# Evacuating the scan's summed tiles with ScalarE, and adding the other direction's sum on TensorE

## The chip, the cores and the metric

The kernel runs on one core of a Trainium2 chip. The metric is device time in microseconds (us) of one execution; the median of several runs counts. A core has TensorE (matmuls, which write into PSUM), VectorE, ScalarE, GpSimd (POOL in the profile) and SyncE (SP, which only issues transfers here). They run side by side, each through its own list of instructions in order, and wait for one another through semaphores.

## The reference, cut to what matters

An image batch of 8 x 96 x 48 x 48 goes through two residual blocks. The first holds a selective scan in four directions over the L = 2304 pixels, for 192 channels with 16 states each; the second is a channel-split attention with 8 heads. What the change touches is the sum over states and over directions:

```python
def step(h, xs_t):
    d_t, u_t, B_t, C_t = xs_t
    dA = jnp.exp(d_t[..., None] * A)
    h = h * dA + (d_t * u_t)[..., None] * B_t[:, :, None, :]
    y = jnp.einsum('bkdn,bkn->bkd', h, C_t)
    return (h, y)
...
ys = ys[:, 0:2] + ys[:, 2:4, :, ::-1]
y = ys[:, 0] + ys[:, 1].reshape(Bb, Dd, Ww, Hh).transpose(0, 1, 3, 2).reshape(Bb, Dd, L)
...
attn = jax.nn.softmax(jnp.einsum('bhnd,bhmd->bhnm', q, k) * SCALE, axis=-1)
```

All data are float32, and L is the same 2304 for the attention's pixels.

## The kernel before

The eight batch items go one after another. For each, a stage `directions` runs the scans, and a stage `back` does the rest (norms, projections, convolutions, the preparation of the attention). The attention of one batch item runs inside the scan stage of the next, so the scan stage of batch 0 has no attention in it, and after the scan stage of batch 7 an attention of its own follows. In the scan stage of batch 0 some TensorE work of the next item's first convolutions takes the place of the attention.

Inside the scan stage, `kk` counts the K = 4 directions in the order 0, 2, 1, 3, so that an odd `kk` is the reverse of the even `kk` before it. A direction has NS = 3 stretches (`q`), 12 in a batch; a stretch has BODY = 24 steps (`t`). A step is one third (768 pixels) of a tile `T` of 8 channels x 16 states on 128 partitions, so SPT = 3 steps make a tile, a stretch has 8 tiles, a direction 24, and the whole run 768. What each engine does in step t, in this order:

- **ScalarE**: the decay, an Exp of 128x768 (L1260); exponentials of the attention's scores, 2 to 4 a step, each 128x384 out of PSUM (L1273); in some steps parts of the next direction's preparation (`job_stage`, L1114 to L1122) or of the softmax's end (`leftover`).
- **TensorE**: the broadcast of u in two matmuls (L1831, L1832), which must wait for the scan of step t - 2, because there are two PSUM slots for u; where t % 3 is 2 or 0, two parts of the sum over states (`sum_tile`, L1844); scores (L1924); the product with v (L1856). A score needs one of two PSUM banks (`SCAN_RING = 2`), that is, an exponential of ScalarE two scores before. Single jobs of the next direction (L1873, L1877) and the softmax's denominators (L1862, in step 3) and projections (L1866, step 8) stand in between.
- **VectorE**: the product with B in place in PSUM (`mult_b`, L1479), which waits for the broadcast; where t % 3 = 0, the evacuation of a summed tile (`y_evacuate`); then the scan (`scan_chunk`, L1500), which waits for the decay and for its own product.
- **GpSimd**: the product with C into `hc` (L1038), which the sums read, and the jobs' additions.
- **SP**: loads of delta for later steps, each behind the scan that frees its buffer, and, in steps 5 to 8 of a stretch after an odd direction, the stores of finished parts of `y_acc`.

The sum of a tile is 16 matmuls in four parts i = 0 to 3, each with four matmuls for the four quadrants of PSUM bank BANK_Y; parts 0 and 1 stand in the step with t % 3 = 2 after the tile, parts 2 and 3 in the next one (t % 3 = 0). Part 0 waits until the tile before is evacuated (semaphore `y_ev`), and part 3 marks the tile as summed (`hc_used`). The evacuation in the step where parts 2 and 3 are issued is

```python
dve.wait_ge(s["hc_used"], kidx * NT + q * (2 * TG) + (T + 1))
dst = y_acc[:, bass.ds(q * (2 * TG * YP) + T * YP, YP)]
if add:
    dve.tensor_tensor(dst, bank(BANK_Y, n=YP), dst, ALU.add).then_inc(s["y_ev"], 1)
else:
    dve.tensor_copy(dst, bank(BANK_Y, n=YP)).then_inc(s["y_ev"], 1)
```

with `add` set for odd `kk`: the reverse direction is added to the one that lies in `y_acc`. The tile has 128 partitions and YP = 144 columns. The last two tiles of a batch are evacuated after `front_sums`, which takes statistics of the next image on VectorE. The order of everything is written out by hand (`SCORES_AT`, `JOB_START`): steps 2, 3, 7, 8, 13 and 14 of a stretch, where the jobs stand, have two scores, steps 17 to 22 four, the others three.

Of the kernel before, what the change touches and what calls it, by code (L numbers as in the profile page):

```python
# [142 lines left out]
def build(nc, NB, a, out):  # L143
    ctx = ExitStack()
    with ctx:
# [27 lines left out]
        ident = sb("ident", [C, C])  # L173
# [909 lines left out]
        def _(act):  # L1083
# [11 lines left out]

            def job_stage(kidx, k, q, j, name, bk, first):
# [143 lines left out]
            def stretch(b, kk, q, first, ab, more, scan=True):  # L1240
# [14 lines left out]
                for t in range(BODY):  # L1255
                    if scan:
                        n = kidx * DSTEPS + q * BODY + t
                        act.wait_ge(delta_loaded[t % RD], ((kidx * NS + q) * (BODY // RD) + (t // RD + 1)) * 16)
                        apart(act)
                        act.activation(da_ring[t % RD], da_ring[t % RD], ACT.Exp,  # L1260
                                       scale=a_cols[:, bass.ds(q * (2 * TG) + (k * NG * TG + t // SPT), 1)])\
                            .then_inc(s["da_ready"], 1)
                    if att and not att_first:
                        leftover(f, t, slots["den", 0], slots["proj", 0])
# [45 lines left out]
            def directions(b, ab, more, fb):  # L1310
                act.preload_act_table_set(LN_EXP_TABLES)
                for kk in range(K):
                    stretches(act, lambda q, first: stretch(b, kk, q, first, ab, more))
                act.wait_ge(s["y_ev"], (b + 1) * K * NT)
# [85 lines left out]
        def _(dve):  # L1400
# [100 lines left out]

            def y_evacuate(kidx, q, T, add, parts_of=None):

                if parts_of is not None:
                    dve.wait_ge(s["q_stored"], (parts_of + 1) * 48)

                dve.wait_ge(s["hc_used"], kidx * NT + q * (2 * TG) + (T + 1))
                dst = y_acc[:, bass.ds(q * (2 * TG * YP) + T * YP, YP)]
                if add:
                    dve.tensor_tensor(dst, bank(BANK_Y, n=YP), dst, ALU.add).then_inc(s["y_ev"], 1)  # L1510
                else:
                    dve.tensor_copy(dst, bank(BANK_Y, n=YP)).then_inc(s["y_ev"], 1)

# [6 lines left out]
            def stretch(b, kk, q, first, ab, more, scan=True):  # L1520
# [3 lines left out]
                for t in range(BODY):  # L1524
                    if scan:
                        mult_b(kidx, kk, q, t, first)
                        if kk == 2 and t == 2 * SPT:

                            dve.wait_ge(y_stored[q], b * 512 + 256)
                        if t % SPT == 0 and not (first and kk == 0 and t < 2 * SPT):  # L1530
                            T = t // SPT - 2
                            if first and T < 0:

                                y_evacuate(kidx - 1, NS - 1, T + 2 * TG, (kk - 1) % 2)
                            else:
                                y_evacuate(kidx, q, T, kk % 2,
                                           ab if kk == 0 and first and t == 2 * SPT else None)
# [27 lines left out]
            def directions(b, ab, more, fb):  # L1565
                for kk in range(K):
# [4 lines left out]
                    if kk + 1 == K:  # L1571
                        for T in (2 * TG - 2, 2 * TG - 1):
                            y_evacuate(kidx, NS - 1, T, kk % 2)
# [117 lines left out]
        def _(pe):  # L1691
# [189 lines left out]
            def stretch(b, kk, q, first, ab, more, scan=True):  # L1881
# [49 lines left out]
                def sum_part(t, n):  # L1931

                    T, i = (t // SPT - 1, n) if t % SPT else (t // SPT - 2, 2 + n)
                    if T >= 0:
                        sum_tile(kidx, q, T, i, first and kk == 0)
                    elif not first:
                        sum_tile(kidx, q - 1, T + 2 * TG, i)
                    elif kk:
                        sum_tile(kidx - 1, NS - 1, T + 2 * TG, i)
# [67 lines left out]
            def directions(b, ab, more, fb):  # L2007
                for kk in range(K):
                    stretches(pe, lambda q, first: stretch(b, kk, q, first, ab, more))
                for n in range(8 * TG - 6, 8 * TG):  # L2010
                    sum_tile(b * K + K - 1, NS - 1, n // 4, n % 4)
                last_leftover(ab, fb)

            def back(b, fb):
# [79 lines left out]
                for j in range(5):  # L2094
                    for m in range(4 * j, min(4 * j + 4, MB)):
                        col = (m % 4) * C
                        ins = pe.transpose(ps[:, 5 - j, col:col + C], qkv[2][:, m * 128:(m + 1) * 128],
                                           ident[:, :])
# [85 lines left out]
```

## Time and profile before

| | |
|---|---|
| three runs | 9732.62, 9754.21, 9758.53 us; median 9754.21 |
| profiled execution | span 9740.8 us |
| busy in the span | TensorE 7944.9 us (82%), VectorE 7310.0 (75%), ScalarE 6412.8 (66%), GpSimd 6059.2 (62%) |
| mean granted clock of TensorE | 0.823 |
| transfers | 158 GB/s on the mean |

The profile is one execution. Busy time is the sum of an engine's instructions; TensorE's matmuls are pipelined and their ends are modelled, so its busy share is not a share of its peak, and the distance between the starts of two matmuls says more than their length. "Idle before" of a group of instructions is time in which the engine had nothing running just ahead of them, with the line that ended it.

### The profile page before, as it was taken

The numbers are of one execution on the slowest core, as the hardware profiler recorded it, in microseconds if no ns is written. First come the engines' busy times: TensorE is split into PE (matmuls) and PEld (weight loads), VectorE is DVE, ScalarE is ACT, GpSimd is POOL, SyncE is SP. The second block draws the span as 40 slices with busy tenths as digits, with TensorE's granted clock in tenths as the row PEclk, the third lists the DMA queues.
The fourth block names the chain that finished last, engine by engine and source line by source line (L and its number), as shares of the span: only waits on it lengthen the run. The fifth ranks groups of instructions, "written<-read, shape, count | busy, mean of one in ns | idle before, by whom it ended". The sixth has DMA issues, their size and how long they took to land.

```text
span 9740.8 us, 176695 instructions
## 1 busy us (share of the span) xinstructions
PE 7944.9 (82%) x54736; PEld 2565.6 (26%) x54736; DVE 7310.0 (75%) x6576; ACT 6412.8 (66%) x11830; POOL 6059.2 (62%) x4450
## 2 busy tenths in 40 slices
PE   5687679898798977888688987989878894988668
PEld 2222222222222232222222222222222221222222
DVE  1899759896599947998488965999669895999620
ACT  2344358784687836886477855878468783877478
POOL 0788538883588825887278853888358782887310
PEclk7565579997898978988789977989789895999789
DMA  2566436663466625666166643666346652665310
GB/s 81 187 199 209 142 103 192 203 198 93 145 199 205 189 64 186 197 198 186 60 189 202 197 140 102 198 205 197 91 155 197 197 182 87 195 203 185 93 28 21
DMA packets 767150, 1534.78 MB, mean 158 GB/s; under 512 B 85304, under 2 KB 411428, under 8 KB 757232
## 3 DMA queue, kind: packets, MB, share of 16 engines
q1 hardware_dynamic: 761584, 1520.71, 49.1%
q8 instruction: 471, 7.72, 0.3%
q14 instruction: 487, 3.99, 0.1%
q10 hardware_dynamic: 4608, 2.36, 0.1%
HBM read 1270.29 MB, written 252.44 MB: 156 GB/s over the span
## 4 chain that ended last, share of the span: by engine, by line
PE 36%; DVE 21%; issue 19%; ACT 8%; DMA 7%; POOL 4%; SPq 4%; ACTq 1%; DVEq 0%; POOLq 0%
PE ps L1924 6%; DVE rings L1500 6%; PE ps L1856 6%; DVE ps L1479 5%; PE ps L1844 5%; DVE job_buf L1500 5%; PE ps L1790 5%; ACT probs_buf L1273 3%; PE ps L1831 2%; DMA job_u<-u_scratch 2%; POOL hc_buf L1038 2%; PE ps L2042 1%; PE ps L2041 1%; DMA st_buf<-delta_scratch 1%; PE ps L2072 1%
## 5 line engine op out<-in xcount | busy, mean ns | idle before, releaser
L1273 ACT ACTIVATE probs_buf<-ps 128x384 f32<-128x384 f32 x6912 | 3113.3, 490 | 851.1 <-PE ps L1924 796.0
L1038 POOL TENSOR_TENSOR hc_buf<-rings,rep 128x768 f32<-128x768 f32 x1152 | 2092.5, 1816 | 1067.6 <-DVE rings L1500 856.6
L1924 PE MATMUL ps<-qp_buf,kp_buf 108*128 108x384 bf16 x6912 | 2217.3, 348 | 547.4 <-ACT probs_buf L1273 220.5
L1038 POOL TENSOR_TENSOR hc_buf<-job_buf,rep 128x768 f32<-128x768 f32 x1152 | 2092.4, 1816 | 773.2 <-DVE job_buf L1500 769.9
L1479 DVE TENSOR_TENSOR ps<-ps,rep 128x768 f32<-128x768 f32 x2304 | 2174.7, 944 | 270.5 <-PE ps L1832 268.3
L1856 PE MATMUL ps<-probs_buf,v_buf 128*13 128x384 f32 x13824 | 1573.5, 530 | 27.3 <-ACT probs_buf L1273 16.6
L1844 PE MATMUL ps<-hc_buf,sum_states 128*32 128x144 f32 x24576 | 1538.4, 335 | 43.5 <-DVE y_acc L1510 33.5
L1500 DVE TENSOR_TENSOR_SCAN job_buf<-rings,ps 128x768 f32<-128x768 f32 x768 | 1368.1, 1781 | 65.3 <-ACT rings L1260 12.1
L1831 PE MATMUL ps<-st_buf,pick_channel 96*128 96x512 bf16 x2304 | 1001.8, 435 | 476.3 <-DVE rings L1500 174.0
L1924 PEld LDWEIGHTS ps<-qp_buf,kp_buf 108*128 108x128 bf16 x6912 | 631.5, 97 | 2757.9 <-ACT probs_buf L1273 1885.4
L1260 ACT ACTIVATE st_buf<-st_buf,a_cols 128x768 f32<-128x768 f32 x1152 | 1069.3, 930 | 212.3 <-DMA st_buf<-delta_scratch 211.5
L1260 ACT ACTIVATE rings<-rings,a_cols 128x768 f32<-128x768 f32 x1152 | 1062.5, 927 | 35.3 <-DMA rings<-delta_scratch 35.0
L1844 PEld LDWEIGHTS ps<-hc_buf,sum_states 128*32 128x32 f32 x24576 | 556.6, 118 | 999.5 <-issue 929.9
L1500 DVE TENSOR_TENSOR_SCAN rings<-st_buf,job_buf,ps 128x768 f32<-128x768 f32 x384 | 696.5, 1814 | 58.6 <-ACT st_buf L1260 6.2
L1500 DVE TENSOR_TENSOR_SCAN rings<-rings,job_buf,ps 128x768 f32<-128x768 f32 x384 | 696.3, 1813 | 51.4 <-DVE ps L1479 1.0
L1500 DVE TENSOR_TENSOR_SCAN job_buf<-st_buf,rings,ps 128x768 f32<-128x768 f32 x384 | 695.7, 1812 | 45.1 <-POOL hc_buf L1038 2.7
L1832 PE MATMUL ps<-st_buf,pick_channel 96*128 96x256 bf16 x2304 | 699.9, 304 | 0.0
L1500 DVE TENSOR_TENSOR_SCAN rings<-st_buf,ps 128x768 f32<-128x768 f32 x384 | 672.5, 1751 | 7.0 <-issue 3.1
L344 POOL TENSOR_TENSOR rep<-rep,job_buf 96x1152 f32<-96x1152 f32 x128 | 333.2, 2621 | 465.4 <-ACT job_buf L328 465.4
L1831 PEld LDWEIGHTS ps<-st_buf,pick_channel 96*128 96x128 bf16 x2304 | 228.0, 99 | 1070.0 <-issue 420.8
L1009 POOL TENSOR_TENSOR att_buf<-att_buf 128x384 f32<-128x384 f32 x96 | 95.9, 999 | 445.8 <-ACT att_buf L1287 445.8
L1649 DVE TENSOR_SCALAR y_acc<-ps 96x1152 f32<-96x1152 f32 x32 | 43.3, 1354 | 433.8 <-PE ps L2086 433.8
(196 smaller groups left out, 8098.1 us busy)
## 6 DMA issues: line engine op xcount, KB each, us to landing
st_buf<-delta_scratch SPq DMA_DIRECT2D x1152, 384.0 KB
rings<-delta_scratch SPq DMA_DIRECT2D x1152, 384.0 KB
part_scratch<-job_buf SPq DMA_DIRECT2D x1152, 72.0 KB, 3.8
st_buf<-part_scratch SPq DMA_DIRECT2D x192, 432.0 KB, 7.0
rep<-xd_scratch SPq DMA_DIRECT2D x192, 384.0 KB
job_u<-u_scratch SPq DMA_DIRECT2D x192, 192.0 KB
delta_scratch<-job_buf SPq DMA_DIRECT2D x192, 192.0 KB, 6.3
qp_buf<-qk_scratch SPq DMA_DIRECT2D x864, 36.0 KB
```

The costliest lines, as they stand in the source:

```text
L344: pool.tensor_tensor(dst, dst, tmp[i % 3], ALU.add).then_inc(s["tap_added"], 1)
L1038: pool.tensor_tensor(hc[tile % 2][:, chunk(kk, v)], h_ring[t % 2], rep_third(1, kk, v), ALU.mult).then_inc(s["hc_ready"], 1)
L1260: act.activation(da_ring[t % RD], da_ring[t % RD], ACT.Exp, scale=a_cols[:, bass.ds(q * (2 * TG) + (k * NG * TG + t // SPT), 1)])\
L1273: act.activation(probs[(m % 2) * HG + h], bank(slots["score", p]), ACT.Exp, scale=SCALE)\
L1479: dve.tensor_tensor(u_slot(t), u_slot(t), rep_third(0, kk, t % SPT), ALU.mult)\
L1500: dve.tensor_tensor_scan(o, d0, d1, init, ALU.mult, ALU.add).then_inc(s["h_ready"], 1)
L1790: ins = pe.matmul(square(bank(2 + i, p)), conv_w[i][:, tap * p:(tap + 1) * p], window(pads[i][:, :], tap, 8), start=(tap == 0), stop=(tap ...
L1831: pe.matmul(u_slot(t, 0, 512), pick(t), src[:, 0:512], start=True, stop=True)
L1832: pe.matmul(u_slot(t, 512, SC), pick(t), src[:, 512:SC], start=True, stop=True).then_inc(s["ubc"], 1)
L1844: ins = pe.matmul(ps[32 * j:32 * j + 32, BANK_Y, 0:YP], sum_states[:, 32 * i:32 * i + 32], hc[T % 2][:, col:col + YP], start=(i == 0), sto ...
L1856: ins = pe.matmul(ps[32 * h:32 * h + 13, BANK_PV, 0:PC], v_cols[:, m * HEADS + hg * HG + h, :], probs[(m % 2) * HG + h], start=(m == 0), s ...
L1924: pe.matmul(bank(slots["score", p]), k_parts[:, h, m * 128:(m + 1) * 128], q_ring[:, (kk * NS + q) % 2, h, :], start=True, stop=True).then ...
```

## The change

ScalarE gets the function `y_evacuate`, always as a copy, and calls it where t % 3 = 1, behind the decay of that step, one step later than VectorE did. VectorE loses it. Where the direction is the second of a pair (`kk` odd), TensorE opens the tile's sum with an identity matmul that puts what lies in `y_acc` into the bank, and the sums then start without clearing the bank. For that the constant `ident` grows from 96x96 to 128x128, and the transposes that used it take a slice.

```diff
+            def y_evacuate(kidx, q, T, parts_of=None):
+
+                if parts_of is not None:
+                    act.wait_ge(s["q_stored"], (parts_of + 1) * 48)
+                act.wait_ge(s["hc_used"], kidx * NT + q * (2 * TG) + (T + 1))
+                act.copy(y_acc[:, bass.ds(q * (2 * TG * YP) + T * YP, YP)], bank(BANK_Y, n=YP)).then_inc(s["y_ev"], 1)
...
                         act.activation(da_ring[t % RD], da_ring[t % RD], ACT.Exp,
                                        scale=a_cols[:, bass.ds(q * (2 * TG) + (k * NG * TG + t // SPT), 1)])\
                             .then_inc(s["da_ready"], 1)
+                        if kk == 2 and t == 2 * SPT + 1:
+
+                            act.wait_ge(y_stored[q], b * 512 + 256)
+                        if t % SPT == 1 and not (first and kk == 0 and t < 2 * SPT):
+                            T = t // SPT - 2
+                            if first and T < 0:
+                                y_evacuate(kidx - 1, NS - 1, T + 2 * TG)
+                            else:
+                                y_evacuate(kidx, q, T, ab if kk == 0 and first and T == 0 else None)
...
                     stretches(act, lambda q, first: stretch(b, kk, q, first, ab, more))
+                for T in (2 * TG - 2, 2 * TG - 1):
+                    y_evacuate(b * K + K - 1, NS - 1, T)
                 act.wait_ge(s["y_ev"], (b + 1) * K * NT)
...
                     if scan:
                         mult_b(kidx, kk, q, t, first)
-                        if kk == 2 and t == 2 * SPT:
-
-                            dve.wait_ge(y_stored[q], b * 512 + 256)
-                        if t % SPT == 0 and not (first and kk == 0 and t < 2 * SPT):
-                            T = t // SPT - 2
-                            if first and T < 0:
-
-                                y_evacuate(kidx - 1, NS - 1, T + 2 * TG, (kk - 1) % 2)
-                            else:
-                                y_evacuate(kidx, q, T, kk % 2,
-                                           ab if kk == 0 and first and t == 2 * SPT else None)
...
-            def sum_tile(kidx, q, T, i, first=False):
+            def sum_tile(kidx, q, T, i, add, first=False):
...
                         pe.wait_ge(s["y_ev"], kidx * NT + q * (2 * TG) + T)
+                    if add:
+                        pe.matmul(bank(BANK_Y, n=YP), ident[:, :], y_acc[:, bass.ds(q * (2 * TG * YP) + T * YP, YP)],
+                                  start=True, stop=False)
                 for j in range(4):
                     col = (4 * j + i) * YP
                     ins = pe.matmul(ps[32 * j:32 * j + 32, BANK_Y, 0:YP], sum_states[:, 32 * i:32 * i + 32],
-                                    hc[T % 2][:, col:col + YP], start=(i == 0), stop=(i == 3))
+                                    hc[T % 2][:, col:col + YP], start=(i == 0 and not add), stop=(i == 3))
```

## Rows read from the trace of the kernel before

**Rows 1.** Windows: the scan stage of batch 1, each engine's busy us, clock, transfers.

```profile
1393.00:2263.00 870.00, 770.36 (x6340) 233.60 (x6338) 786.67 (x684) 688.57 (x1326) 703.03 (x526) 0.89 0.60 193
```

**Rows 2.** Timeline of VectorE in batch 1, a tile: start, length, line, operation.

```profile
1675.19 1.75 DVE L1500 TENSOR_TENSOR_SCAN rings<-st_buf,ps 128x768 f32<-128x768 f32 x1
...
1677.93 1.81 DVE L1500 TENSOR_TENSOR_SCAN job_buf<-st_buf,rings,ps 128x768 f32<-128x768 f32 x1
...
1680.74 1.81 DVE L1500 TENSOR_TENSOR_SCAN rings<-st_buf,job_buf,ps 128x768 f32<-128x768 f32 x1
...
1683.32 0.30 DVE L1510 TENSOR_TENSOR y_acc<-ps,y_acc 128x144 f32<-128x144 f32 x1
1683.54 1.75 DVE L1500 TENSOR_TENSOR_SCAN job_buf<-rings,ps 128x768 f32<-128x768 f32 x1
```

**Rows 3.** Groups of VectorE in the run: busy us, mean ns, idle before, releasers.

```profile
L1512 DVE COPY y_acc<-ps 128x144 f32<-128x144 f32 x384 | 115.4, 300 | 110.2 <-PE ps L1844 105.1
L1510 DVE TENSOR_TENSOR y_acc<-ps,y_acc 128x144 f32<-128x144 f32 x384 | 115.0, 299 | 88.5 <-PE ps L1844 84.5
```

**Rows 4.** Timeline of TensorE in the same tile.

```profile
1674.81 0.38 PE L1831 MATMUL ps<-st_buf,pick_channel 96*128 96x512 bf16 x1
...
1676.97 0.71 PE L1924 MATMUL ps<-qp_buf,kp_buf 108*128 108x384 bf16 x2
1677.52 0.38 PE L1831 MATMUL ps<-st_buf,pick_channel 96*128 96x512 bf16 x1
...
1683.18 0.38 PE L1831 MATMUL ps<-st_buf,pick_channel 96*128 96x512 bf16 x1
```

**Rows 5.** Timeline of ScalarE in the same tile, in brackets idle time before and releaser.

```profile
1675.60 0.94 ACT L1260 ACTIVATE st_buf<-st_buf,a_cols 128x768 f32<-128x768 f32 x1
1676.43 1.79 ACT L1273 ACTIVATE probs_buf<-ps 128x384 f32<-128x384 f32 x4
1678.11 0.93 ACT L1260 ACTIVATE st_buf<-st_buf,a_cols 128x768 f32<-128x768 f32 x1
...
1680.39 0.87 ACT L1273 ACTIVATE probs_buf<-ps 128x384 f32<-128x384 f32 x2 [0.55 <-PE ps L1924]
```

**Rows 6.** Groups of TensorE in the whole run.

```profile
L1844 PE MATMUL ps<-hc_buf,sum_states 128*32 128x144 f32 x24576 | 1538.4, 335 | 43.5 <-DVE y_acc L1510 33.5 <-POOL hc_buf L1038 10.0
L1831 PE MATMUL ps<-st_buf,pick_channel 96*128 96x512 bf16 x2304 | 1001.8, 435 | 476.3 <-DVE rings L1500 174.0 <-DVE job_buf L1500 118.7 <-issue 81.6
...
L1877 PE MATMUL ps<-job_d,dt_proj_b 12*64 12x384 f32 x384 | 96.3, 580 | 82.7 <-DMA job_u<-u_scratch 81.6 <-ACT probs_buf L1273 0.9
```

**Rows 7.** Groups of TensorE in the scan stage of batch 0 (261 to 1111).

```profile
L1831 PE MATMUL ps<-st_buf,pick_channel 96*128 96x512 bf16 x288 | 165.7, 575 | 244.5 <-DVE rings L1500 101.0 <-DVE job_buf L1500 95.5 <-DMA st_buf<-part_scratch 47.1
```

**Rows 8.** Groups of TensorE in the first stretch of batch 1 (1393 to 1475).

```profile
L1831 PE MATMUL ps<-st_buf,pick_channel 96*128 96x512 bf16 x24 | 11.8, 490 | 23.3 <-DVE v_buf L1666 15.8 <-DVE rings L1500 5.1 <-DVE job_buf L1500 2.3
```

**Rows 9.** Timeline of VectorE in batch 1, steps 3 and 4 of a stretch.

```profile
1701.45 0.31 DVE L1510 TENSOR_TENSOR y_acc<-ps,y_acc 128x144 f32<-128x144 f32 x1 [1.13 <-PE ps L1844]
...
1703.33 0.94 DVE L1479 TENSOR_TENSOR ps<-ps,rep 128x768 f32<-128x768 f32 x1
```

**Rows 10.** Timeline of TensorE in the same two steps.

```profile
1702.68 0.27 PE L1832 MATMUL ps<-st_buf,pick_channel 96*128 96x256 bf16 x1
```

**Rows 11.** Groups of ScalarE in the whole run.

```profile
L1273 ACT ACTIVATE probs_buf<-ps 128x384 f32<-128x384 f32 x6912 | 3113.3, 490 | 851.1 <-PE ps L1924 796.0
...
L1238 ACT COPY xd_stage<-ps 128x384 f32<-128x384 f32 x54 | 25.4, 471 | 29.6 <-PE ps L1743 14.9 <-PE ps L1761 7.0 <-PE ps L1803 3.8
...
L1189 ACT COPY pad_a<-ps 128x480 f32<-128x480 f32 (+1 forms) x42 | 23.2, 552 | 18.9 <-PE ps L1777 18.5
```

**Rows 12.** The chain that ended last, before batch 0's scan: start, us, work.

```profile
50.20 12.01 PE ps L1790 x36
```

**Rows 13.** Timeline of TensorE in step 7 of the same stretch: a lone pair.

```profile
1710.84 0.91 PE L1873 MATMUL ps<-job_d,dt_proj_a 12*128 12x384 f32 x2
1711.68 0.34 PE L1924 MATMUL ps<-qp_buf,kp_buf 108*128 108x384 bf16 x1
```

More of the change, by code:

```diff
@@ L172, in build @@
         head_ones = sb("head_ones", [C, C])
-        ident = sb("ident", [C, C])
+        ident = sb("ident", [128, 128])
         pick_den = sb("pick_den", [128, 128])
@@ L1500, in scan_chunk @@
                 dve.tensor_tensor_scan(o, d0, d1, init, ALU.mult, ALU.add).then_inc(s["h_ready"], 1)
[L1502 to L1510, printed above, removed]
-                else:
-                    dve.tensor_copy(dst, bank(BANK_Y, n=YP)).then_inc(s["y_ev"], 1)
             def leftover(f, t):
@@ L1526, in stretch @@
                         mult_b(kidx, kk, q, t, first)
-                        if kk == 2 and t == 2 * SPT:
-                            dve.wait_ge(y_stored[q], b * 512 + 256)
-                        if t % SPT == 0 and not (first and kk == 0 and t < 2 * SPT):
-                            T = t // SPT - 2
-                            if first and T < 0:
-                                y_evacuate(kidx - 1, NS - 1, T + 2 * TG, (kk - 1) % 2)
-                            else:
-                                y_evacuate(kidx, q, T, kk % 2,
-                                           ab if kk == 0 and first and t == 2 * SPT else None)
                     if att and not att_first:
@@ L1570, in directions @@
                         front_sums(fb)
-                    if kk + 1 == K:
-                        for T in (2 * TG - 2, 2 * TG - 1):
-                            y_evacuate(kidx, NS - 1, T, kk % 2)
                 if ab is not None:
@@ L1934, in sum_part @@
                     if T >= 0:
-                        sum_tile(kidx, q, T, i, first and kk == 0)
+                        sum_tile(kidx, q, T, i, kk % 2, first and kk == 0)
                     elif not first:
-                        sum_tile(kidx, q - 1, T + 2 * TG, i)
+                        sum_tile(kidx, q - 1, T + 2 * TG, i, kk % 2)
                     elif kk:
-                        sum_tile(kidx - 1, NS - 1, T + 2 * TG, i)
+                        sum_tile(kidx - 1, NS - 1, T + 2 * TG, i, (kk - 1) % 2)
                 def next_job(j):
@@ L2010, in directions @@
                 for n in range(8 * TG - 6, 8 * TG):
-                    sum_tile(b * K + K - 1, NS - 1, n // 4, n % 4)
+                    sum_tile(b * K + K - 1, NS - 1, n // 4, n % 4, 1)
                 last_leftover(ab, fb)
@@ L2097, in back @@
                         ins = pe.transpose(ps[:, 5 - j, col:col + C], qkv[2][:, m * 128:(m + 1) * 128],
-                                           ident[:, :])
+                                           ident[0:C, 0:C])
                     ins.then_inc(s["v_tr"], 1)
@@ L2169 @@
     arrays["head_ones"] = np.kron(np.eye(HEADS), np.ones((HD, HD))).astype(f32)
-    arrays["ident"] = np.eye(C, dtype=f32)
+    arrays["ident"] = np.eye(128, dtype=f32)
     den = np.zeros((128, 128), f32)
```

## The prediction

> **What bounds the kernel now.** I read the windows first, then three timelines of the same few microseconds, one for each engine, then what each engine waited for. The row of one middle batch [rows 1] shows VectorE busy for 786.67 of 870 us (90%), TensorE for 770.36 (89%), ScalarE for 688.57 (79%). By that VectorE looks like the engine to relieve. The timelines say otherwise.
>
> VectorE's step is one multiply of L1479 and one scan. The reader is to see two distances between scans [rows 2]. From 1677.93 to 1680.74 there is no evacuation: 2.81 us. From 1680.74 to 1683.54 there is one, of 0.30 us at 1683.32: 2.80 us. The scan has to wait for the end of the multiply ahead of it, and the evacuation fits into that wait. So the 0.30 us themselves are worth nothing; only what VectorE waits ahead of the evacuation can be: 110.2 + 88.5 = 198.7 us in the whole run [rows 3].
>
> Now TensorE in the same tile [rows 4]. Broadcasts of L1831 open its steps, at 1674.81, at 1677.52 and, after one that isn't shown, at 1683.18: 8.37 us for the three steps of a tile. VectorE's tile, from 1675.19 to 1683.54 [rows 2], takes 8.35. Both are as fast as each other, and the question is who waits for whom. ScalarE [rows 5] starts the decay at 1675.60, four score exponentials at 1676.43 and the next decay at 1678.11, without a gap. TensorE's last two scores of that step start at 1676.97 [rows 4], as the first exponential ends (1676.43 + 0.49), for they need its bank; the next broadcast follows them. One step on, ScalarE has a gap of 0.55 us at 1680.39, which a score of TensorE ends. So the two go hand in hand through two score banks: in a step with t % 3 = 1, which has no sums, ScalarE is full and TensorE waits for it; in the other two it is the other way round. This ring sets the pace in the seven batches with attention. TensorE's waits bear it out: its broadcasts waited 174.0 + 118.7 = 292.7 us for scans in the whole run [rows 6], of which 101.0 + 95.5 = 196.5 lie in the first batch, which has no attention [rows 7]. That leaves 96.2 us in seven batches, 1.1 us for each of their 84 stretches, which take some 70 us; and about 7.4 us of it per batch (5.1 + 2.3) lie in the first stretch alone [rows 8].
>
> **Removed from VectorE.** 768 evacuations: 0, hidden as above; without that cover 768 x 0.30 = 230 us. Their waits: a long one comes back at step 3 of a stretch. There [rows 9] the evacuation waited 1.13 us, to 1701.45, and the next multiply started at 1703.33. That multiply needs the broadcast whose second half ran from 1702.68 for 0.27 us, to 1702.95 [rows 10]. Without the wait VectorE would be 1.13 us earlier and then stand still for the broadcast: 0.38 us are won and 0.75 come back one line further on. Even the 0.38 stay only if the ring is no later for the rest of the stretch. As it sets the pace, I take 0 for the waits; the bounds are 0 and 198.7.
>
> **Added to ScalarE.** One copy of 128x144 a tile, behind the decay of a step with t % 3 = 1, where ScalarE is full, and ahead of the exponentials that TensorE waits for. Its wait for the sums costs nothing: they are issued ahead of the last scores of the step before, whose exponentials ScalarE has done by then. Price: its copies out of PSUM take 552 ns for 480 columns and 471 for 384 [rows 11], 0.84 ns a column, so 471 - 240 x 0.84 = 269 ns for 144. Four exponentials in a row took 1.79 us [rows 5] and one alone takes 0.49 [rows 11], so (1.79 - 0.49) / 3 = 0.43 each, 0.06 less than alone: a copy in the row delays by 0.21 us. Bounds: 0, if the gap of 0.55 us in the next step takes it in, and 0.31, without overlap and with 0.04 for the wait. I take 0.21, as the rows show no gap at this place: 672 tiles in seven batches x 0.21 = 141 us. Queued behind it are the step's exponentials and the next decay. The decay of 1675.60 serves the scan of 1677.93 and ends 1.4 us before it, so VectorE doesn't feel 0.21 us directly.
>
> **Added to TensorE.** Where kk is odd, half of the tiles, an identity matmul of 144 columns in f32, two passes, ahead of the tile's first sum, in a step with t % 3 = 2, where TensorE is full. The trace has no such operation. From below: dense f32 passes of 384 columns with 128 weight columns go at 12.01 / 36 = 0.334 us [rows 12], 0.87 ns a column, so 2 x 0.125 = 0.25 us, the weights loaded out of sight. From above: a lone f32 pair (L1873), also with 128 weight columns, held TensorE from 1710.84 to 1711.68, 0.84 us [rows 13]. Without 240 columns in each of its two passes (2 x 0.209) 0.42 are left, and I take that, since this pair stands among scores as the new one would. 336 tiles x 0.42 = 141 us (84 to 282).
>
> The other edits (sums that start without a clear, a wider constant, sliced transposes) add no instruction: 0. In the first batch ScalarE has no scores, and TensorE waited 196.5 us for scans [rows 7]: 48 identity matmuls, even at 0.84, are 40 us under that cover: 0, and 40 without it. The evacuation's flag, one step later, is asked for by the sums of t % 3 = 2, which stand behind scores that need later exponentials: no new wait. The y stores on SP ask for it at step 5, behind a load that waits for a later scan: 0.
>
> **Sum.** 141 + 141 = 282 us go into the ring. Taken back: TensorE's waits for scans vanish first. Of 96.2 us, 7 x 7.4 = 52 lie in first stretches, which can use 8 copies x 0.21 = 1.7 us each, 12 in all; so 96 - 52 + 12 = 56. L1877's matmuls waited 81.6 us for a transfer [rows 6]; a third, 27, I let take in what came late before it. At a batch's end the last sums waited for an evacuation that stood behind VectorE's statistics, 33.5 us [rows 6]; I count a quarter, 8, for POOL's last product would hold them nearly as long. 282 - 56 - 27 - 8 = 191 us. The profiled execution's span is 9740.8 us, 13 under the median of the runs, 9754.2, from which I count: 9754 + 191 = **9945 us**, 1.9% slower.
>
> **The rivals.** *VectorE is the bound after all*, and its 198.7 us of waits go for good: 9754 - 199 = 9555. For it speaks the highest busy share; against it, that TensorE hardly ever waits for a scan. The point that decides is whether the ring has 0.2 us of room in a tile. The Trainium skill, "Perfetto Trace Analysis", section "Identifying the Most-Contended Engine", has the engine with the highest occupancy (TensorE judged in another way) as the one to optimize first; by that rule it is VectorE, and a change that takes work from it should pay. The trace speaks against the rule here with its 2.80 and 2.81 us. Chance 0.10.
> *Hidden after all*: a batch leaves ScalarE 870 - 689 = 181 us idle and TensorE 100, and these take in 96 x 0.21 = 20 and 48 x 0.42 = 20: 9754, or up to 30 less by kept waits. Against it: the idle time doesn't lie in the steps that get the work. Chance 0.12.
> *Dearer*: 0.84 for the pair and 0.31 for the copy: 672 x 0.31 + 336 x 0.84 - 91 = 399, so 10153. The granted clock is 0.89 here [rows 1]; should it sink with the new waits, each matmul of the ring costs more as well. Chance 0.08.
> The forecast has 0.70. Its own range goes from half of the copies taken in and the pair at 0.25 (71 + 84 - 91 = 64, so 9818) to a copy at 0.31 and a pair at 0.63, halfway to the dearest (208 + 212 - 91 = 329, so 10083).
>
> **How the numbers follow.** 0.3%, 29 us, is about what a measurement can tell from no change. Faster is the first rival, 0.10; same is the second, 0.12; slower are the forecast and the third, 0.78. The range of 9745 to 10080 leaves out the faster case and the dearest.
>
> **What would show it.** y_acc evacuations on ScalarE, 768, near 270 ns; VectorE's scans still 2.8 us apart where nothing is late. Broadcasts of the tile read above 8.6 us after one another where kk is even and 9.0 where it is odd, against 8.37. VectorE's waits for L1832 grow, TensorE's waits for scans shrink in the batches with attention, and the 870 us of such a batch grow by 27. The first batch stays within 5 us. I am wrong if the even tiles stay at 8.37, for then ScalarE had room, or if the stage gets shorter, for then VectorE was the bound.

## The result, and the profile after

The changed kernel takes 9811.78 us (median of 4 runs, 9784.64 to 9824.99), the kernel before beside it 9743.42 us (4 runs, 9730.92 to 9758.53). The ratio is 1.0064, 95% interval 1.0043 to 1.0085: 0.64% slower, some 62 us. The direction was forecast, the size was not: 1.9% and 191 us stood in the prediction. The profiled execution has a span of 9820.4 us against 9740.8. Three single runs, one each of e4, of e7 and of the kernel before (beside e9 to e11), lie far above the others of their kernel and are in no median here.

First the windows over the scan stages of the changed kernel, for batches 1 and 7 and the sum over all seven batches with attention (stretch and its length, then busy us and instructions of TensorE, its weight loads, VectorE, ScalarE and POOL, the granted clock, transfers):

```profile
1387.00:2264.00 877.00, 763.89 (x6434) 248.81 (x6432) 774.28 (x588) 707.30 (x1421) 702.92 (x526) 0.91 0.61 191
...
8316.00:9185.00 869.00, 753.07 (x6407) 239.31 (x6406) 771.90 (x587) 689.93 (x1385) 662.61 (x471) 0.92 0.59 184
sum 6138.00, PE 5371.34 PEld 1730.97 DVE 5417.31 ACT 4931.89 POOL 4879.37; mean PE 767.33 PEld 247.28 DVE 773.90 ACT 704.56 POOL 697.05
```

The same sum for the kernel before:

```profile
sum 6047.00, PE 5352.06 PEld 1618.77 DVE 5502.37 ACT 4801.49 POOL 4877.23; mean PE 764.58 PEld 231.25 DVE 786.05 ACT 685.93 POOL 696.75
```

The seven stages are 6138 - 6047 = 91 us longer, 13 us each on the mean where 27 were forecast. Batch 0 hardly moved (848.6 to 846.3 us from its first multiply to its last scan). VectorE has 85 us less work, ScalarE 130 more. TensorE got 672 matmuls there and yet is busy only 19 us longer, while its clock in batch 1 stands at 0.91 against 0.89 [rows 1]. For that last pair of numbers the prediction had no term.

The tile that was read before, the same stretch and the same steps. TensorE of the changed kernel first (start, length, line, operation, in brackets idle time and releaser):

```profile
1667.43 0.38 PE L1823 MATMUL ps<-st_buf,pick_channel 96*128 96x512 bf16 x1
...
1669.78 0.72 PE L1919 MATMUL ps<-qp_buf,kp_buf 108*128 108x384 bf16 x2 [0.28 <-ACT probs_buf L1289]
1670.33 0.38 PE L1823 MATMUL ps<-st_buf,pick_channel 96*128 96x512 bf16 x1
1670.55 0.27 PE L1824 MATMUL ps<-st_buf,pick_channel 96*128 96x256 bf16 x1
1670.66 0.41 PE L1835 MATMUL ps<-y_acc,ident 128*128 128x144 f32 x2
1671.00 0.45 PE L1839 MATMUL ps<-hc_buf,sum_states 128*32 128x144 f32 x8
...
1673.40 0.38 PE L1823 MATMUL ps<-st_buf,pick_channel 96*128 96x512 bf16 x1
1673.62 0.27 PE L1824 MATMUL ps<-st_buf,pick_channel 96*128 96x256 bf16 x1
1673.83 0.45 PE L1839 MATMUL ps<-hc_buf,sum_states 128*32 128x144 f32 x8
...
1676.23 0.38 PE L1823 MATMUL ps<-st_buf,pick_channel 96*128 96x512 bf16 x1
```

From 1667.43 to 1676.23 the three steps take 8.80 us, against 8.37 [rows 4]. In the step at 1670.33, with the pair, the sums begin 0.45 us after the broadcast's second half (1670.55 to 1671.00); in the next, without one, 0.21 (1673.62 to 1673.83). So the pair costs 0.24 us. The step at 1667.43 takes 2.90 where it took 2.71 [rows 4]. ScalarE shows why:

```profile
1668.23 0.94 ACT L1267 ACTIVATE st_buf<-st_buf,a_cols 128x768 f32<-128x768 f32 x1
1669.05 0.28 ACT L1101 COPY y_acc<-ps 128x144 f32<-128x144 f32 x1
1669.21 1.81 ACT L1289 ACTIVATE probs_buf<-ps 128x384 f32<-128x384 f32 x4
1670.92 0.93 ACT L1267 ACTIVATE st_buf<-st_buf,a_cols 128x768 f32<-128x768 f32 x1
```

From decay to decay it is 2.69 us (1668.23 to 1670.92), where it was 2.51 [rows 5]: the copy delays by 0.18 us, and TensorE's last scores wait 0.28 for it. VectorE has its scans at the old distance, 2.75, 2.80 and 2.81 us:

```profile
1668.01 1.75 DVE L1518 TENSOR_TENSOR_SCAN rings<-st_buf,ps 128x768 f32<-128x768 f32 x1
...
1670.76 1.81 DVE L1518 TENSOR_TENSOR_SCAN job_buf<-st_buf,rings,ps 128x768 f32<-128x768 f32 x1
...
1673.56 1.81 DVE L1518 TENSOR_TENSOR_SCAN rings<-st_buf,job_buf,ps 128x768 f32<-128x768 f32 x1
...
1676.37 1.75 DVE L1518 TENSOR_TENSOR_SCAN job_buf<-rings,ps 128x768 f32<-128x768 f32 x1
```

So VectorE's tile takes 8.36 us (1668.01 to 1676.37) while TensorE's takes 8.80. VectorE feels nothing here, because TensorE is ahead of it and loses some of its lead. The lead is the time from the end of a broadcast to the start of its multiply. On the mean of the 42 stretches of odd `kk` in batches 1 to 7 it is 0.59 us in step 23, where it was 1.88. VectorE pays later, in steps 3, 4, 6 and 9: there its multiplies wait 3.56 us a stretch for broadcasts instead of 0.67.

In a stretch whose kk is even there is no pair. TensorE's broadcasts of such a tile in batch 1, of the changed kernel:

```profile
1894.26 0.38 PE L1823 MATMUL ps<-st_buf,pick_channel 96*128 96x512 bf16 x1
...
1902.81 0.38 PE L1823 MATMUL ps<-st_buf,pick_channel 96*128 96x512 bf16 x1
```

That is 8.55 us for three steps, 0.18 more than 8.37.

These single tiles are typical. Taken from the start of one broadcast to the start of the next, steps 19 to 21 take on the mean of 42 stretches each 8.56 us where kk is even and 8.80 where it is odd, and 8.38 and 8.37 in the kernel before.

The groups of the changed kernel over the whole run, TensorE's and then ScalarE's and VectorE's (busy us, mean ns, idle time before them, releasers):

```profile
L1919 PE MATMUL ps<-qp_buf,kp_buf 108*128 108x384 bf16 x6912 | 2220.8, 348 | 677.3 <-ACT probs_buf L1289 351.5 <-ACT job_buf L1123 198.2 <-DMA kp_buf<-qk_scratch 67.5
...
L1839 PE MATMUL ps<-hc_buf,sum_states 128*32 128x144 f32 x24576 | 1528.1, 333 | 3.0 <-POOL hc_buf L1038 3.0
L1823 PE MATMUL ps<-st_buf,pick_channel 96*128 96x512 bf16 x2304 | 986.0, 428 | 422.6 <-DVE rings L1518 140.9 <-DVE job_buf L1518 109.0 <-issue 78.1
...
L1835 PE MATMUL ps<-y_acc,ident 128*128 128x144 f32 x768 | 181.0, 321 | 19.9 <-POOL hc_buf L1038 19.9
...
L1872 PE MATMUL ps<-job_d,dt_proj_b 12*64 12x384 f32 x384 | 93.0, 563 | 72.6 <-DMA job_u<-u_scratch 71.3 <-ACT probs_buf L1289 1.1
```

```profile
L1101 ACT COPY y_acc<-ps 128x144 f32<-128x144 f32 x768 | 208.0, 271 | 199.1 <-PE ps L1839 199.1
```

```profile
L1497 DVE TENSOR_TENSOR ps<-ps,rep 128x768 f32<-128x768 f32 x2304 | 2180.6, 946 | 524.3 <-PE ps L1824 522.4
```

And two of the kernel before that stood in no row ahead:

```profile
L1924 PE MATMUL ps<-qp_buf,kp_buf 108*128 108x384 bf16 x6912 | 2217.3, 348 | 547.4 <-ACT probs_buf L1273 220.5 <-ACT job_buf L1116 171.6 <-DMA kp_buf<-qk_scratch 66.4
```

```profile
L1479 DVE TENSOR_TENSOR ps<-ps,rep 128x768 f32<-128x768 f32 x2304 | 2174.7, 944 | 270.5 <-PE ps L1832 268.3
```

TensorE's scores wait 131 us longer for ScalarE's exponentials (220.5 to 351.5), about what the copies delay, 672 x 0.18 = 121; with the copy alone (e5 below) this wait is 347.5. VectorE's 198.7 us of waits ahead of its evacuations [rows 3] are gone, and its multiplies wait 254 us longer for a broadcast (268.3 to 522.4): the wait moved one line on. TensorE's waits for scans shrank from 292.7 [rows 6] to 140.9 + 109.0 = 249.9 us, and by 27 in the seven batches (batch 0 fell from 196.5 [rows 7] to 180.7).

So the trace shows 672 x 0.18 + 336 x 0.24 = 121 + 81 = 202 us put into the ring, 91 us of which the stages kept. What gave back the other 111 is what the experiments ask.

### The profile page after: what moved, and what is told of

Same layout as the page of the kernel before. It is cut to its first block, busy times and chain, and to the rows that moved or that the text cites. A ratio compares the mean times of both kernels' runs of the same rounds, so it can differ in the third digit from the quotient of the medians.

```text
span 9820.4 us, 178231 instructions
## 1 busy us (share of the span) xinstructions
PE 7977.0 (81%) x55504; PEld 2703.3 (28%) x55504; DVE 7208.3 (73%) x5808; ACT 6566.5 (67%) x12598; POOL 6062.1 (62%) x4450
## 4 chain that ended last, share of the span: by engine, by line
PE 46%; DVE 14%; issue 13%; ACT 13%; DMA 6%; SPq 4%; POOL 3%; ACTq 1%; DVEq 0%; POOLq 0%
PE ps L1919 10%; PE ps L1839 8%; PE ps L1851 8%; PE ps L1782 5%; ACT probs_buf L1289 4%; DVE ps L1497 4%; DVE rings L1518 3%; DVE job_buf L1518 3%; PE ps L1823 3%; DMA job_u<-u_scratch 2%; DMA st_buf<-delta_scratch 2%; PE ps L2037 1%; PE ps L2036 1%; POOL hc_buf L1038 1%; PE ps L1824 1%
## 5 line engine op out<-in xcount | busy, mean ns | idle before, releaser
L1919 PE MATMUL ps<-qp_buf,kp_buf 108*128 108x384 bf16 x6912 | 2220.8, 348 | 677.3 <-ACT probs_buf L1289 351.5
L1497 DVE TENSOR_TENSOR ps<-ps,rep 128x768 f32<-128x768 f32 x2304 | 2180.6, 946 | 524.3 <-PE ps L1824 522.4
L1851 PE MATMUL ps<-probs_buf,v_buf 128*13 128x384 f32 x13824 | 1550.1, 522 | 27.2 <-ACT probs_buf L1289 16.5
L1823 PE MATMUL ps<-st_buf,pick_channel 96*128 96x512 bf16 x2304 | 986.0, 428 | 422.6 <-DVE rings L1518 140.9
```

Of the source, the lines that this page charges most:

```text
L1497: dve.tensor_tensor(u_slot(t), u_slot(t), rep_third(0, kk, t % SPT), ALU.mult)\
L1823: pe.matmul(u_slot(t, 0, 512), pick(t), src[:, 0:512], start=True, stop=True)
L1851: ins = pe.matmul(ps[32 * h:32 * h + 13, BANK_PV, 0:PC], v_cols[:, m * HEADS + hg * HG + h, :], probs[(m % 2) * HG + h], start=(m == 0), s ...
L1919: pe.matmul(bank(slots["score", p]), k_parts[:, h, m * 128:(m + 1) * 128], q_ring[:, (kk * NS + q) % 2, h, :], start=True, stop=True).then ...
```

## The experiments

Theory A is the prediction's: the ring of TensorE and ScalarE sets the pace and VectorE's waits are worth nothing. Theory B: VectorE is the bound and its 199 us were won, but dearer additions took them back. Theories C and D came later. "Odd stretches" are those of odd `kk` in batches 1 to 7, 42 of them; "even stretches" are the other 42.

**e1, the pair alone.** The kernel before with the identity pair; VectorE keeps the evacuation, always as a copy.

```diff
-                if add:
-                    dve.tensor_tensor(dst, bank(BANK_Y, n=YP), dst, ALU.add).then_inc(s["y_ev"], 1)
-                else:
-                    dve.tensor_copy(dst, bank(BANK_Y, n=YP)).then_inc(s["y_ev"], 1)
+                dve.tensor_copy(dst, bank(BANK_Y, n=YP)).then_inc(s["y_ev"], 1)
...
+                    if add:
+                        pe.matmul(bank(BANK_Y, n=YP), ident[:, :], y_acc[...], start=True, stop=False)
```

> The identity matmul is kept, the evacuation goes back to VectorE at its old place, as a copy in every direction. Theory A (the ring of TensorE and ScalarE sets the pace, VectorE's waits are worth next to nothing): the pair delays a full step by 0.24 us, as the changed kernel's trace has it, 336 x 0.24 = 81 us, of which TensorE's waits for scans take in about half: 9743 + 40 = 9783 us, 9755 to 9815. Theory B (VectorE's 199 us of waits were won by the change and more than given back by the copy and the pair): no waits won, all of the pair paid, 9743 + 81 = 9824 us or more.

Measured: 9788.88 us, ratio 1.0038 (1.0024 to 1.0052), 42 us above 9747.14 for the kernel before. Theory A has it.

**e2, the copy in ScalarE's gap.** The changed kernel with the copy one step earlier, behind the second exponential of a step with t % 3 = 0.

```diff
-                        if t % SPT == 1 and not (first and kk == 0 and t < 2 * SPT):
-                            y_evacuate(...)
...
+                        if p == now[min(1, len(now) - 1)]:
+                            evacuate(t)        # acts where t % SPT == 0
```

> The changed kernel, with ScalarE's copy moved two exponentials on: behind the second exponential of the step with t % 3 = 0, where the row of the kernel before shows ScalarE idle for 0.38 to 0.55 us. The pair stays. Theory A: the copy costs nothing there, the 121 us of it (672 x 0.18) go, the pair's 81 are mostly taken in by the waits for scans: 9743 us, 9715 to 9775. Theory B: the waits of 199 us are won and only the pair is paid: 9743 - 199 + 81 = 9625 us.

Measured: 9783.29 us, 1.0039 (1.0023 to 1.0054). Theory B falls. Theory A missed as well: it had the copy free there, at 9715 to 9775 us.

**e3, the same without the pair,** and so without the addition of the two directions.

```diff
-                    if add:
+                    if False:
                         pe.matmul(bank(BANK_Y, n=YP), ident[:, :], y_acc[...], start=True, stop=False)
```

> As the run with the copy in the gap, without the identity matmul: the first direction's sums are overwritten by the second's, so the addition of the two is left out. No engine has more to do than before in a step where it is full, and VectorE has no evacuation at all: the most that this offloading can bring. Theory A: 9743 less 10 to 40, 9703 to 9733 us. Theory B: 9743 - 199 = 9544 us.

Measured: 9778.44 us, 1.0031 (1.0020 to 1.0043). VectorE is freed of every evacuation, TensorE gets nothing, and the kernel is slower by 31 us. None of VectorE's 199 us was won, nor the 14 to 44 that theory A allowed here. VectorE's multiplies now wait 482.9 us for broadcasts, 215 more than in the kernel before:

```profile
L1504 DVE TENSOR_TENSOR ps<-ps,rep 128x768 f32<-128x768 f32 x2304 | 2178.4, 946 | 484.1 <-PE ps L1831 482.9
```

In steps 18 to 23 the copy is indeed out of sight (TensorE's steps there are as before), but steps 4 and 5 of a stretch, where ScalarE also has its jobs, are 0.18 and 0.28 us longer; that the gap is full there is likely, but no row shows it. The Trainium skill, "Perfetto Trace Analysis", section "Identifying the Most-Contended Engine", would have one optimize the engine with the highest occupancy first. VectorE, at 90%, was relieved here, at the cost of copies on ScalarE, and the run disagrees with the rule.

**e4, the pair twice** in the changed kernel.

```diff
                         pe.matmul(bank(BANK_Y, n=YP), ident[:, :], y_acc[...], start=True, stop=False)
+                        pe.matmul(bank(BANK_Y, n=YP), ident[:, :], y_acc[...], start=True, stop=False)
```

> The changed kernel with the identity matmul issued twice; the second starts the bank afresh, so the result is the same. Theory A: the slack that took in part of the first pair is used up, so the second counts nearly in full, 336 x 0.24 = 81 us in the attention batches, and nothing in the first batch: 9812 + 80 = 9892 us, 9870 to 9915. Theory B: the same 81, so this run doesn't tell the two apart; it prices the pair. At the 0.42 us of the prediction it would be 9812 + 141 = 9953 us.

Measured: 9883.88 us, 1.0142 (1.0122 to 1.0162): 72 us above the changed kernel; 0.42 would have been 141. In the odd stretches steps 11, 17 and 20, which hold a pair and run at the full clock, are 0.25 us longer than in the changed kernel, so a second pair delays TensorE by that much.

**e5, the copy alone** at its changed place.

```diff
-                    if add:
+                    if False:
                         pe.matmul(bank(BANK_Y, n=YP), ident[:, :], y_acc[...], start=True, stop=False)
...
-                                    hc[T % 2][:, col:col + YP], start=(i == 0 and not add), stop=(i == 3))
+                                    hc[T % 2][:, col:col + YP], start=(i == 0), stop=(i == 3))
```

> The changed kernel without the identity pair; the addition of the two directions is left out, so VectorE is relieved of all evacuations and TensorE gets nothing. Theory A (the ring of TensorE and ScalarE sets the pace, and what is given back are TensorE's waits for scans) has 0.18 us for each of 672 copies, 121 us, less the 56 us of the prediction: 9812 us (9795 to 9830). If the prices of the two parts simply add, it is the changed kernel less what the pair alone cost (9812 - 42): 9770 us (9755 to 9785). Theory B (VectorE's waits are won) has it under 9700.

Measured: 9801.75 us, 1.0056 (1.0043 to 1.0069), in theory A's range. But the copy alone costs 52 us, the pair alone 42, both 62: on top of the copy the pair costs 10, where theory A would have it cost more there, not less. One number of the profiles went with it, the granted clock over the run: 0.823 before and 0.824 with the copy alone (e3, e5), but 0.828 to 0.832 wherever one pair was added (e1, e2, the changed kernel) and 0.842 in e4. Where it is low, the trace of the kernel before shows. TensorE in steps 13 and 14 of the stretch read above, and the window of step 14:

```profile
1657.45 0.86 PE L1877 MATMUL ps<-job_d,dt_proj_b 12*64 12x384 f32 x4
1658.24 0.34 PE L1924 MATMUL ps<-qp_buf,kp_buf 108*128 108x384 bf16 x1
1659.51 0.50 PE L1924 MATMUL ps<-qp_buf,kp_buf 108*128 108x384 bf16 x1 [0.94 <-ACT job_buf L1116]
1659.81 0.63 PE L1831 MATMUL ps<-st_buf,pick_channel 96*128 96x512 bf16 x1
...
1664.14 0.61 PE L1831 MATMUL ps<-st_buf,pick_channel 96*128 96x512 bf16 x1
```

```profile
1659.81:1664.14 4.33, 4.33 (x30) 0.91 (x28) 4.06 (x4) 3.10 (x7) 4.33 (x4) 0.50 0.71 209
```

**e6, the kernel before, filled.** **e7, filled at step 13 alone.** **e8, the changed kernel, filled as e6.**

```diff
+FILL = {1: 3, 4: 6, 7: 3, 13: 3}        # e7: {13: 3}
...
+                def filler(t):
+                    if not (scan and prev and t in FILL):
+                        return
+                    pe.wait_ge(s["y_ev"], kidx * NT + q * (2 * TG) + t // SPT - 1)
+                    for _ in range(FILL[t]):
+                        pe.matmul(ps[:, BANK_Y, YP:512], pick_channel[:, 0:128],
+                                  pick_channel[:, 0:512 - YP], start=True, stop=True)
...
+                    if len(now) == 2:
+                        filler(t)
                     for p in now[1:2]:
                         score(p)
...
                     for p in now[2:]:
+                        if p == now[-1]:
+                            filler(t)
                         score(p)
```

> The kernel before with idle TensorE time filled: 3, 6, 3 and 3 matmuls of 368 columns in bf16, whose result nobody reads, ahead of the last score of steps 1, 4, 7 and 13 of each of 77 stretches, where TensorE waited 0.87, 1.64, 0.91 and 0.96 us for ScalarE. Theory C: the granted clock falls to its lower level behind these waits, and what the change adds to TensorE was partly given back because it left fewer of them; then filling them keeps the clock up, steps 2, 3 and 14 get shorter by up to 1.5 us together and 1.1 us, and the time falls by 0.5 to 2.6 us a stretch: 9547 to 9709 us. Theory A, with matmuls of fixed price, has no change: 9747 us (9735 to 9775).

> The same with the filling of step 13 alone, the place where the trace shows the lower clock most often (0.59 in step 14). Theory C: step 14 falls from 4.0 us towards 2.9, 0.4 to 1.1 us in each of 77 stretches: 9662 to 9716 us. Theory A: 9747 us (9735 to 9765).

> The changed kernel with the same filling as in the first filled run. Theory C: where the clock is up in both kernels it has nothing to give back, and the change costs more than its 62 us: 110 to 200 us above the filled kernel before. Theory A: the distance stays at 62 us (45 to 80).

Measured: e6 9677.77 us, 0.9931 (0.9918 to 0.9944); e7 9738.06 us, 0.9990 (0.9981 to 1.0000); e8 9729.92 us, 0.9982 (0.9970 to 0.9993). More work on TensorE makes the kernel 72 us faster: the clock is a price of its own here. But in e7 theory C missed, and theory A's range has the time: the clock rose to 0.834 and step 14 got shorter by 73 us in all, while steps 2, 13, 15 and 16 got longer by 67. One place alone mostly moves the waits. In e8 theory C missed as well, and again theory A's range has it: the distance to e6 is 52 us, no more than without filling. An explanation found afterwards is that the clock still rose there, from 0.845 to 0.855, so that the filling had not taken away what theory C lives on.

**e9, e10, e11: more filling**, in the kernel before, in the changed one, and in e1.

```diff
-FILL = {1: 3, 4: 6, 7: 3, 13: 3}
+FILL = {1: 5, 2: 2, 4: 9, 7: 5, 13: 5}  # step 2: ahead of the broadcast
```

> The kernel before with more of the same filling: 5, 9, 5 and 5 matmuls at steps 1, 4, 7 and 13, and 2 ahead of the broadcast of step 2, since the first filled run still left 0.40, 0.70, 0.45, 0.49 and 0.51 us idle at these places. Theory C (the granted clock falls behind TensorE's waits) has fewer stretches at the lower level and 9640 us (9605 to 9675). Theory A, with fixed prices, has the filling run into the work behind it: above the 9678 us of the first filled run, 9690 to 9730.

> The changed kernel with that larger filling. Theory C: where little is left for the clock to give back, the change costs more than its 62 us: 75 to 145 us above the kernel before with the same filling. Theory A: 62 us (45 to 75).

> The identity pair alone (VectorE evacuates, as a copy), with the larger filling. Theory C: without the clock to pay for it the pair costs its 0.24 us in each of 336 tiles, 65 to 85 us above the kernel before with the same filling, against 42 without any. Theory A: 42 us (30 to 55) as without.

Measured: e9 9635.33 us, 0.9886 (0.9868 to 0.9904); e10 9729.31 us, 0.9977 (0.9966 to 0.9988); e11 9717.66 us, 0.9959 (0.9945 to 0.9973). Steps 13 and 14 of e9, and the window of its step 14:

```profile
1644.18 0.34 PE L1925 MATMUL ps<-qp_buf,kp_buf 108*128 108x384 bf16 x1
1644.35 0.94 PE L1948 MATMUL ps<-pick_channel 96*128 96x368 bf16 x5
1645.48 0.34 PE L1925 MATMUL ps<-qp_buf,kp_buf 108*128 108x384 bf16 x1 [0.18 <-ACT job_buf L1117]
1645.65 0.38 PE L1832 MATMUL ps<-st_buf,pick_channel 96*128 96x512 bf16 x1
...
1648.22 0.39 PE L1832 MATMUL ps<-st_buf,pick_channel 96*128 96x512 bf16 x1
```

```profile
1645.65:1648.22 2.57, 2.56 (x29) 0.73 (x28) 2.44 (x3) 2.52 (x6) 2.57 (x3) 1.00 0.55 190
```

The wait of 0.94 us is now 0.18, the step behind it runs at 1.00 and takes 2.57 us instead of 4.33. In e11 the pair costs 82 us over e9, as theory C had it (81 are issued), and the clock over the run is the same in both, 0.855. Yet the traces do not bear that reading out. The profiled executions are 89.5 us apart. Of these the odd stretches, which hold the pairs, have 33, with 85 us less time at the lower clock; the even ones, to which next to nothing was added, have 36, with 56 us more; 20 lie elsewhere. The equal mean clock hides two opposite changes, and as far as one execution of each kernel shows, the full price is a coincidence. The 94 us between e10 and e9 are in theory C's range but prove little too: steps 1 and 4 are 92 us longer in e10, 30 of which are the copies' own, and 32 come back in steps 2 and 3.

**e12, a version that beats both.** e9 with the third job's loads one step earlier.

```diff
-LOAD_JOB = (20, 2, 9)
+LOAD_JOB = (20, 2, 8)
```

> The kernel before with the larger filling, and the loads of a stretch's third job issued at step 8 instead of 9. In the filled runs TensorE's largest wait left in a step was the transfer of that job at step 13, 95 to 102 us in the seven batches, and step 14 still ran at a clock of 0.78 to 0.90. If this load starts too late, one step, 2.7 us, takes most of the wait away and keeps the clock up in step 14: 9550 to 9605 us. If the load only waits in another place (its queue, or TensorE's other waits come forward), no change: 9635 us (9615 to 9655).

Measured: 9596.02 us, 0.9857 (0.9841 to 0.9873), 1.4% faster than the kernel before. TensorE's wait for that transfer, 125.7 us over the run of e9, is 34.5:

```profile
L1878 PE MATMUL ps<-job_d,dt_proj_b 12*64 12x384 f32 x384 | 89.5, 544 | 35.6 <-DMA job_u<-u_scratch 34.5 <-ACT probs_buf L1274 0.9
```

**e13, e14: the copy alone, filled** (the edits of e5, with the filling of e6 and of e9), to see the pair on top of it. Theory D: the copy opens waits into which the pair falls.

> The copy alone at its changed place (no identity pair; the addition of the two directions is left out), with the smaller filling. Together with the filled changed kernel, 9730 us, it gives the pair's price on top of the copy. Theory C: unfilled that price was 10 us (9812 - 9802), because the granted clock rose from 0.824 to 0.831; with the waits filled the clock has less to give and the price is 25 to 80 us, so this run is at 9650 to 9705 us. Theory D: the pair's time falls into waits that the copy opens, whatever the clock does; then the price stays at 10 us and this run is at 9720 us (9710 to 9735).

> The same with the larger filling, against the changed kernel with it, 9729 us. Theory C: 9649 to 9690 us, the pair on top of the copy at 40 to 80 us. Theory D: 9719 us (9705 to 9735).

Measured: e13 9704.24 us, 0.9957 (0.9944 to 0.9970); e14 9700.57 us, 0.9959 (0.9945 to 0.9973). The pair on top costs 26 and 29 us, more than D's 10, less than the 40 that C had at least for e14.

The table has the seven places at which a pair was added. The second column is from the medians. The other two are from the profiled executions: what the odd stretches grew by, and how much less of their time lay at the lower clock. Of the 81 us that were issued each time, about 76 stand in the odd stretches.

| pair added to | price by medians, us | growth of the odd stretches, us | lower clock there, us less |
|---|---|---|---|
| the kernel before (e1) | 42 | 34 | 72 |
| the copy in the gap (e3 to e2) | 5 | 10 | 155 |
| the copy at its changed place (e5 to the changed kernel) | 10 | 27 | 96 |
| the same, filled (e13 to e8) | 26 | 3 | 113 |
| the same, filled more (e14 to e10) | 29 | 38 | 19 |
| the changed kernel (e4) | 72 | 45 | 89 |
| the kernel before, filled more (e9 to e11) | 82 | 33 | 85 |

Each price by medians is uncertain by 20 to 30 us (from the intervals of two ratios), each growth by 5 to 21 (from the scatter of seven batches). Steps 11, 17 and 20, at the full clock, pay 0.22 to 0.28 us for the pair in all seven rows, so it is issued at full price everywhere; yet no row has the odd stretches grow by the 76 us. The product with v takes 1.48 us at the lower clock (at 1662.73 in the kernel before) and 0.84 at the full one (at 1656.06), nearly twice as long. I therefore estimate that the clock gave back half of the last column at the most. Added to the growth it comes to 70 to 90 us in five rows, which is the issued price; in the two between filled copies it comes to 60 and 48.

Where this happens, the kernel before and the changed one show. Steps 2 and 3 of an odd stretch take 8.20 us together instead of 9.14, although step 2 has a pair in two of three stretches, and have 2.44 us at the lower clock instead of 5.20. Steps 5 and 8, with a pair each, take 1.69 us longer and have 5.06 at the lower clock instead of 2.12. The stretches at the lower clock moved, and there is less of them in all.

So theory C is shown as a mechanism by e6 and e9, where filling alone raised the clock and shortened the kernel, and by the table it can carry nearly all that came back of the pair in five of seven places. That it is the whole reason is not shown: e7 and e8 came out as theory A had them, and in the two rows between filled copies 18 and 30 us are missing, within the scatter or in waits as D has it.

## Why the prediction was right in direction and wrong in size

*What bounds the kernel*: right where a price was drawn from it. VectorE's waits taken for 0 of 198.7 us are 0 in e2 and e3, the evacuation's 0.30 us is hidden (scans still 2.75 to 2.81 us apart), and the forecast wait for the broadcast one line further on is there, 254 us of it. The rival that VectorE is the bound, 9555 us, is refuted by e3. The tile that was read could not have shown who waits for whom, though: in steps 16 to 23 VectorE's multiplies wait for no broadcast in either kernel, and TensorE is ahead. VectorE waits for TensorE earlier in a stretch, in and behind the steps with jobs.

*The copy*: 0.21 us forecast, 0.18 measured, 121 instead of 141 us. Its mean of 271 ns was forecast as 269, in part by luck: the 552 ns taken for 480 columns [rows 11] is a mean over two shapes; 480 columns on 128 partitions alone took 559, by which 144 come to 251.

*The pair: the step that failed.* "0.42 are left, and I take that, since this pair stands among scores as the new one would": the runs show 0.24, by the starts of the sums and by the full-clock steps of all seven places. The lower bound of 0.25, from dense passes [rows 12], was the price. The lone pair [rows 13] held TensorE 0.17 us beyond its two passes, and this was carried over to the new one as if it belonged to any lone pair; the identity pair paid no such thing, though it stands between a broadcast and sums; why the other one did, no run shows. That is 81 us instead of 141, 60 too much. This term alone does not mend the forecast: with it the sum would be 131 us, still twice the measured.

*What is taken back*: a second step failed here, a term that was put at nothing. The forecast had 91 us from three waits. Waits for scans gave 27 us instead of 56 and L1877's transfer 10 instead of 27 (81.6 to 71.3). The wait for the evacuation at a batch's end, 33.5 us, went, and POOL's last product holds the pair instead, 19.9 + 3.0 where it was 10.0: 21 instead of 8. These are 58 us, and the last 21 lie behind the scan stages. So in the stages 202 us were put in, 37 taken back by waits, and 91 kept: 74 us came back for which the prediction had no term. It named the granted clock only as something that might sink. In the stages the time at the lower clock fell from 1260 to 1153 us instead, worth at most half of the difference, 54. The other 20 stay open; the scatter of the seven batches alone is about as much.

For the whole run the prediction's own sum, with these sizes, is 191 - 20 (copy) - 60 (pair) + 33 (the three waits) = 144 us, where the profiled executions differ by 80 and the runs by 62 to 68.

*Signs named ahead*: 768 copies of 271 ns were as forecast, and so were VectorE's waits for broadcasts going up, TensorE's for scans going down, and batch 0, which moved by 2 us (5 were allowed). The tiles fell short of the signs: the even one at 8.55 (above 8.6 was forecast), the odd one at 8.80 (9.0), and the stage of batch 1 grew by 7 us instead of 27. "Hidden after all" fell on the even tile, which did not stay at 8.37; "dearer" fell on both prices.

## What to carry to other kernels

Ask of an evacuation whether it lies in a wait that its engine has anyway: here two distances between scans, 2.81 us without and 2.80 with it, said that moving it could win nothing, and each engine it was moved to sat in the ring that sets the pace. Price a small added matmul from dense passes of its own shape, and let a lone instruction that had other neighbours be the upper end, not the value. Look for its price in steps at the full clock, and for what comes back step by step: the mean clock of a run can hide two changes of opposite sign, as in e11. Where TensorE's granted clock dips behind short waits, its work is not additive: added work can pay for itself there, and filling the waits can be worth more than the change under study.

## What the runs showed of the hardware

Behind a wait of 0.94 us the next step ran at the lower clock (0.50, 4.33 us); with that wait at 0.18 the same step of e9 ran at 1.00 and took 2.57. Filling such waits with unread matmuls was worth 0.69% at 15 matmuls a stretch and 1.14% at 26 (0.0114 x 9754 = 111 us). The Trainium skill, "TensorE: Matmul & The Clock Gate", section "HAM oscillation — how this bites in real kernels", describes such a pattern, each batch of matmuls starting cold, that is at the lower clock, behind a wait for a transfer. The traces here agree in that the work behind a wait runs at the lower clock (0.50 above); here it is ScalarE that is waited for, and for 0.94 us. The section "Terms" of the same page of the Trainium skill puts the penalty at the throttled time times the share of the clock that is missing; by that e9 would have won 9740.8 x 0.177 - 9637.0 x 0.145 = 327 us. The measurement decides: some 111. Waiting at the lower clock is not the reason in the scan stages, where TensorE was busy for 1120 of the 1260 us at that clock. What TensorE gained was in part lost again: some steps of e9 are 246 us shorter in all, and others, step 13 above all, are 147 us longer.
